# Edge pairs in twos, and one mark of TensorE for two pairs

## The chip, the cores and the metric

The program runs on one core of one Trainium2 chip. The metric is the device time of one launch in microseconds; the kernel before was timed in three runs, of which the median counts. One further execution was recorded by the hardware profiler, and all durations below are from it.

## What is computed

A node table x (6250 x 512) is normalised by rows; two branches are computed from the normalised rows xn and added to x, and a third is added to that sum.

```python
# graph branch: two products, then each node sums the rows of its neighbours
h = jax.nn.relu(xn @ W1 + b1) @ W2 + b2
gnn = h + jax.ops.segment_sum(h[dst], src, num_segments=6250)        # 100000 edges
# mix branch: linear attention with random features, then an MLP
kp, qp = prm_exp(k, w), prm_exp(q, w)                                # k, q, v from layernorm(xn)
y = (qp @ (v^T kp)^T) / (qp @ sum(kp))
y = v + y @ proj_w + proj_b
mix = y + gelu(layernorm(y) @ mlp_w1 + mlp_b1) @ mlp_w2 + mlp_b2
x = x + gnn + mix
# third branch: the half-resolution part of x goes through two small layers
ll_new = gelu(interp(haar_ll(layernorm(x))) @ fc1_w + fc1_b) @ fc2_w + fc2_b
x = x + haar_inverse(ll_new)
```

## The kernel before

The 6250 rows are cut into 25 steps of 250 rows, each step as two tiles of 125. The program runs in this order: a first phase of 25 steps (the k features and the hidden rows of the graph branch, while VectorE (DVE) sorts the edges), a turn, a second phase of 25 steps (v and q, the attention's output y), a short stretch between (BETWEEN), and one loop over v = 0 to 49. For v up to 24 that loop does the third phase, the MLP of step v. For v from 25 on it does the tail: with b = v - 25 it finishes step b, which means the graph branch's second product, the sum of the branches, and the small layers of the third branch.

The sums over edges ride along. The sorted edges are packed into 440 pairs of 2 x 125 edges. For each pair GpSimd (POOL) issues two indirect gathers (line 612) of hidden rows from HBM into a ring of 12 pairs; ScalarE (ACT) builds the one-hot matrices for four pairs at a time (eight ACTIVATE of line 1280 and one of line 1284); TensorE (PE) multiplies one-hot by gathered rows in four matmuls (lines 879, 880 twice, 882) into one of two PSUM banks by turns ("bank" and "turn_bank" in the rows); and DVE adds the bank to the accumulator of its tile (line 1745). After the last matmul of a pair PE marks the semaphore g_mm. Three engines read it: POOL before it overwrites the ring place of the pair 12 places back, ACT before it overwrites a one-hot buffer, and DVE before it adds. DVE's add marks g_add, for which PE waits before it refills the bank.

How many pairs each step takes is a list, THIRD for the loop: 7, 7 and 8 in turn over v = 0 to 23, then 8 for v = 24, then 3 a step for v = 25 to 36 and the rest. Eight pairs go with the turn, 8 with each step of the second phase, 8 with BETWEEN. Within a step `spread` cuts the count over slots that stand between the step's other products: eight slots in the second phase (one pair each), four in the loop (7 is 1, 2, 2, 2; 3 is 0, 1, 1, 1).

The engines run their own instruction queues in the order of the program. In a step v of the tail these orders are:

- PE: ll_transposes (L1075), acc_transposes (L1019), x1_opened first half (L1059), slot 0, fc1 (L1083), x1_opened second half (L1059), slot 1, fc2 (L1093), degree_transposes (L1041), slot 2, x1_products (L1027 to L1029, four times each), slot 3.
- DVE: x1_rows (L1911 to L1918, the row statistics), sums_low (L1897), the adds of slots 0 and 1, ll_rows (L1924 to L1938), out_rows (L1946, L1952), the adds of slots 2 and 3.
- POOL: gathers for every pair whose place in the ring was freed by the pairs of the steps up to v - 1, then `roots` (L621, the inverse standard deviations that ll_rows waits for), then degrees (L632).
- ACT: copies of the transposes (L1344, L1339), the gelu (L1354), the copy of the degrees (L1348), one-hot batches where due, scaled_rows (L1362), which the next x1_opened waits for.

fc2 and x1_products wait for sums_low of the same step; x1_rows waits for x1_products of the step before.

Of the kernel before, what the change touches and what calls it, by code (L numbers as in the profile page):

```python
# [11 lines left out]
P, NT = 125, 50  # L12
STEPS = NT // 2
# [5 lines left out]
PAIRS = E // 256 + NT  # L19
BP = 4  # L20
BATCHES = PAIRS // BP
RING = 3 * BP
# [55 lines left out]
def spread(count, parts):  # L78

    return [count * (i + 1) // parts - count * i // parts for i in range(parts)]  # L80


def pair_counts():

    turn, second, between = 8, [8] * STEPS, 8
    start, lag = turn + sum(second) + between, STEPS
    third = spread(PAIRS - NT + 2 - start, lag - 1)
    while start + sum(third) < PAIRS:
        third.append(min(8 if len(third) < STEPS else 3, PAIRS - start - sum(third)))
    third += [0] * (STEPS + lag - len(third))  # L90
    done = lambda v: start + sum(third[:v])
    assert done(len(third)) == PAIRS
    assert all(done(lag + u - 1) >= PAIRS - NT + 2 * u + 2 for u in range(STEPS))
    return turn, second, between, third, lag


TURN, SECOND, BETWEEN, THIRD, LAG = pair_counts()
# [28 lines left out]
def build_program(nc, d):  # L126
    ctx = ExitStack()
    with ctx:
# [186 lines left out]
        BA, BB, BC, BD, BE, BF = bank  # L315
# [224 lines left out]
        def _(pool):  # L540
# [63 lines left out]
            def gathers(end):  # L604

                for n in range(issued[0], min(end, PAIRS)):
                    if n == 0:
                        pool.wait_ge(k_mm, STEPS * 2 + 1)
                    if n >= RING:
                        pool.wait_ge(g_mm, n - RING + 2)  # L610
                    for h in (0, 1):
                        pool.indirect_dma_start(  # L612
                            out=ring[:, n % RING * 2 + h, 0:HID], out_offset=None, in_=table,
                            in_offset=bass.IndirectOffsetOnAxis(ap=row_of[:, n, h:h + 1], axis=0)
                            ).then_inc(gathered[n % RING], 16)
                issued[0] = max(issued[0], min(end, PAIRS))
# [17 lines left out]
            steps = each_step(0)  # L634
            for v in range(LAST):
                b = v - LAG
                soon = spread(THIRD[v], 4)[0] if 0 <= b + 1 < STEPS and v < STEPS else 0
                gathers(TURN + sum(SECOND) + BETWEEN + sum(THIRD[:v]) + soon + RING)
                if 0 <= b + 1 < STEPS:
                    roots(steps[b + 1])  # L640
                if b + 3 >= DEGREES and b + 3 < STEPS:
                    degrees(steps[b + 3])
# [3 lines left out]
        def _(pe):  # L646
# [4 lines left out]
            for k in range(KC):  # L651
                mm = pe.matmul(BE[:, 0:HID], mean_w[:, :], gnn1_raw[:, k, :], start=k == 0, stop=k == KC - 1)
# [213 lines left out]
            def groups(count):  # L866

                for n in range(group_at[0], group_at[0] + count):
                    if n == 0:
                        pe.wait_ge(ones_in, 2)  # L870
                    if n % BP == 0:
                        pe.wait_ge(hits, n // BP * 2 + 3)
                    pe.wait_ge(gathered[n % RING], 32 * (n // RING + 1))
                    if n >= 2:
                        pe.wait_ge(g_add, n)
                    for h in (0, 1):
                        bk, one_hot, row = (BE, BH)[n % 2], hit[n // BP % 2][:, n % BP * 2 + h, :], ring_h[:, n % RING * 2 + h]
                        if h == 0:
                            pe.matmul(bk[0:P, 0:RW], one_hot, row[:, LOW_AND_ONE], start=True, stop=False)
                        mm = pe.matmul(bk[0:P, 0:HID], one_hot, row[:, HIGH], start=False, stop=False)  # L880
                        if h == 1:
                            mm = pe.matmul(bk[0:P, 0:RW], one_hot, row[:, LOW_AND_ONE], start=False, stop=True)  # L882
                    mm.then_inc(g_mm, 1)
                group_at[0] += count

            def mlp_bias():
# [7 lines left out]
                mm.then_inc(ev("pe_mbias"), 1)  # L894

            def phase2(t, last):
                banks, counts = (BC, BD), spread(SECOND[t.u], 8)
                for m in (0, 1):
                    if t.u > 0:
                        pe.wait_ge(y_read, t.u * 2 + m)  # L900
# [202 lines left out]
            pe.wait_ge(y_read, 2 * STEPS + 1)  # L1103
            for v in range(LAST):
                a, b = v, v - LAG
                counts = spread(THIRD[v], 4)
                if a < STEPS:
                    if 0 <= b + 1:
                        acc_transposes(steps[b + 1])
# [56 lines left out]
        def _(act):  # L1166
# [104 lines left out]
            def one_hots(q):  # L1271
# [3 lines left out]
                if q == 0:  # L1275
                    act.wait_ge(k_mm, STEPS * 2 + 1)
                if q > 1:
                    act.wait_ge(g_mm, BP * (q - 1) + 1)
                for i in range(2 * BP):
                    mm = act.activation(hit[q % 2][:, i, :], iota_h[:, :], ACT.Abs,  # L1280
                                        bias=less_lane[:, q * BP + i // 2, i % 2:i % 2 + 1])
# [90 lines left out]
            act.wait_ge(ev("m1b_ok"), 1)  # L1372
            for v in range(LAST):
                a, b = v, v - LAG
                ahead, counts = TURN + sum(SECOND) + BETWEEN + sum(THIRD[:v]), spread(THIRD[v], 4)
                if 0 <= b + 1 < STEPS and a < STEPS:
                    copy_accT(steps[b + 1])
                if a + 1 < STEPS:
# [34 lines left out]
        def _(dve):  # L1413
# [319 lines left out]
            def add_groups(count):  # L1733

                for n in range(added[0], added[0] + count):
                    if n % BP == 0:
# [1 line left out]
                            pair_off[0:1, n:n + BP], engines=[mybir.EngineType.DVE], min_val=0, max_val=(NT - 1) * RW,  # L1738
                            skip_runtime_bounds_check_because="the offsets are clamped where they are written")
                        offs.update(zip(range(n, n + BP), here))  # L1740
                    dve.wait_ge(g_mm, n + 2)
                    if n > 0:
                        dve.wait_ge(g_add, n + 1)
                    dst = ACC[0:P, bass.ds(offs[n], RW)]
# [63 lines left out]
                dve.drain().then_inc(ev("m1b_ok"), 1)  # L1808

            def phase2(t, more, last):  # L1810
                counts = spread(SECOND[t.u], 8)
                own2.start(t)
                for m in (0, 1):
                    dve.wait_ge(ex, t.g * 2 + m + 2)
# [140 lines left out]
            steps = each_step(0)  # L1955
            for v in range(LAST):
                a, b = v, v - LAG
                counts = spread(THIRD[v], 4)
                if a == 2:
                    scales(EARLY, NT, "other_roots", "other_scales")  # L1960
                elif a == 3:
# [82 lines left out]
```

## Time and profile before

| | us |
|---|---|
| timed, median of 3 runs | 1737.19 (1735.87 to 1739.85) |
| profiled execution, span | 1920.7 |
| PE busy in it | 1662.6 (87%) |
| DVE, ACT, POOL busy | 1043.3, 818.4, 1036.4 |
| BETWEEN (about) | 1095 to 1115 |
| third phase, 25 steps (about) | 1115 to 1686 |
| tail | 1686 to the end |

The profiled execution was 183.5 us longer than the median of the timed runs; its durations of single instructions are read as they are, its waits with care. A row of the trace gives the start, the length, the engine, the line of the kernel, the output and the input by the program's names, and in square brackets how long the engine had been idle before and what released it. "remote" is a release that the profile cannot tie to a recorded instruction at that time.

### The profile page before, as it was taken

What the parts mean: (1) busy time and instruction counts of PE and PEld (TensorE: products, weight loads), DVE (VectorE), ACT (ScalarE), POOL (GpSimd) and SP (SyncE); (2) the same over time, 40 slices, a digit from 0 to 9 for tenths busy, and PEclk for the clock granted to TensorE, in tenths of its full rate; (3) what the DMA queues carried; (4) which work ended last, traced back from release to release, by engine and by line L of the source; (5) the groups of instructions that cost most, each with busy time, mean ns of one, the idle gap of its engine ahead of it and who ended that gap; (6) DMA issues with size and microseconds to landing.
All of it is one profiled execution on the core that took longest, in us unless ns stands there. A gap on an engine that the chain in (4) does not pass through costs nothing.

```text
span 1920.7 us, 25102 instructions
## 1 busy us (share of the span) xinstructions
PE 1662.6 (87%) x8243; PEld 1266.1 (66%) x8243; DVE 1043.3 (54%) x2340; ACT 818.4 (43%) x1892; POOL 1036.4 (54%) x1131
## 2 busy tenths in 40 slices
PE   5999999888889888988898668878988888888997
PEld 4778878776567666766676546656666566656675
DVE  5999999972344444544444322322332322458797
ACT  1235445443233344444433334535544444435643
POOL 3033443346465666666666655666666666657310
PEclk8999999998899999999999879989999899989998
DMA  5123222223255555555555544555554555445432
GB/s 178 38 77 107 86 88 96 81 85 120 88 176 159 155 153 155 154 153 155 156 153 156 160 157 139 161 152 155 163 157 148 156 153 161 155 146 183 150 125 102
DMA packets 87427, 263.63 MB, mean 137 GB/s; under 512 B 18765, under 2 KB 20813, under 8 KB 87298
## 3 DMA queue, kind: packets, MB, share of 16 engines
q0 software_dynamic: 43456, 119.44, 22.4%
q1 hardware_dynamic: 43842, 142.59, 21.8%
q8 instruction: 68, 1.11, 0.2%
q14 instruction: 61, 0.50, 0.1%
HBM read 217.15 MB, written 44.80 MB: 136 GB/s over the span
## 4 chain that ended last, share of the span: by engine, by line
PE 50%; issue 15%; DVE 13%; another core or an unknown queue 9%; ACT 8%; POOL 3%; DMA 1%; DVEq 0%; POOLq 0%; ACTq 0%
PE bank L986 10%; DVE sb_weights L1465 5%; PE bank L995 5%; PE bank L934 4%; ACT sb_weights L1280 3%; PE bank L904 2%; PE bank L905 2%; PE turn_bank L880 2%; PE bank L906 2%; PE bank L880 2%; DVE sb_step L1646 2%; PE bank L730 1%; PE bank L728 1%; PE bank L729 1%
## 5 line engine op out<-in xcount | busy, mean ns | idle before, releaser
L612 POOL DMA_INDIRECT sb_weights<-hidden_rows,sb_weights x880 | 860.3, 978 | 480.5 <-issue 223.8
L1745 DVE TENSOR_TENSOR sb_acc<-sb_acc,bank 125x257 f32 x220 | 92.6, 421 | 388.3 <-PE bank L882 138.9
L1280 ACT ACTIVATE sb_weights<-sb_const,sb_weights 128x125 f16<-128x125 f16 x880 | 266.7, 389 | 84.0 <-remote 31.6
L986 PE MATMUL bank<-sb_weights,sb_step 128*128 128x250 f32 x800 | 205.6, 416 | 79.6 <-ACT sb_weights L1190 43.0
L986 PEld LDWEIGHTS bank<-sb_weights,sb_step 128*128 128x128 f32 x800 | 165.4, 212 | 112.3 <-ACT sb_weights L1190 46.5
L1745 DVE TENSOR_TENSOR sb_acc<-sb_acc,turn_bank 125x257 f32 x220 | 92.4, 420 | 263.1 <-remote 115.7
L995 PE MATMUL bank<-sb_weights,sb_step 128*125 128x512 f32 x400 | 179.8, 592 | 1.4 <-issue 1.4
L1465 DVE TENSOR_TENSOR sb_weights<-sb_weights 128x512 f32<-128x512 f32 (+3 forms) x256 | 164.2, 683 | 3.6
L1198 ACT ACTIVATE sb_step<-sb_step 125x256 f32<-125x256 f32 x100 | 50.2, 506 | 252.5 <-DVE sb_step L1638 245.0
L728 PE MATMUL bank<-sb_w_parts,sb_x_high 128*125 128x512 f32 (+1 forms) x400 | 139.9, 350 | 3.7 <-issue 3.4
L730 PE MATMUL bank<-sb_w_parts,sb_x_low 128*125 128x512 f32 (+1 forms) x400 | 135.8, 340 | 7.2 <-issue 7.1
L1318 ACT COPY sb_step<-bank 128x500 f32<-128x500 f32 x25 | 14.4, 576 | 297.8 <-remote 279.5
L579 POOL TENSOR_SCALAR sb_const<-sb_const 125x2 f32<-125x2 f32 x25 | 10.1, 406 | 238.9 <-ACT sb_step L1182 238.9
L729 PE MATMUL bank<-sb_w_parts,sb_x_high 128*125 128x512 f32 (+1 forms) x400 | 136.0, 340 | 2.9 <-issue 2.5
L1284 ACT ACTIVATE sb_weights<-sb_weights,sb_const 128x1000 f16<-128x1000 f16 x110 | 124.1, 1128 | 3.6
L995 PEld LDWEIGHTS bank<-sb_weights,sb_step 128*125 128x125 f32 x400 | 71.1, 187 | 74.3 <-issue 74.3
L741 PE MATMUL bank<-sb_w_parts,sb_x_high 128*125 128x256 f32 (+1 forms) x300 | 102.5, 342 | 16.8 <-DVE sb_step L1646 14.2
L934 PE MATMUL bank<-sb_const,sb_step 128*125 128x512 f32 x200 | 107.0, 662 | 2.9 <-issue 2.4
L1332 ACT ACTIVATE sb_step<-bank,sb_const 128x250 f32<-128x250 f32 x100 | 41.4, 465 | 135.6 <-PE bank L986 90.2
L742 PE MATMUL bank<-sb_w_parts,sb_x_high 128*125 128x256 f32 (+1 forms) x300 | 94.7, 316 | 0.0
L743 PE MATMUL bank<-sb_w_parts,sb_x_low 128*125 128x256 f32 (+1 forms) x300 | 94.5, 315 | 0.0
L880 PE MATMUL turn_bank<-sb_weights 128*125 128x256 f16 x440 | 87.4, 277 | 6.3 <-issue 6.3
(314 smaller groups left out, 3666.5 us busy)
## 6 DMA issues: line engine op xcount, KB each, us to landing
sb_step<-x SPq DMA_DIRECT2D x63, 500.0 KB
sb_step<-x_t SPq DMA_DIRECT2D x50, 500.0 KB
sb_weights<-hidden_rows,sb_weights POOLq DMA_INDIRECT x880
y_rows<-sb_step SPq DMA_DIRECT2D x25, 500.0 KB
sb_step<-y_rows SPq DMA_DIRECT2D x25, 500.0 KB
z_rows<-sb_step SPq DMA_DIRECT2D x25, 500.0 KB
sb_step<-z_rows SPq DMA_DIRECT2D x13, 500.0 KB
out<-sb_step SPq DMA_DIRECT2D x13, 500.0 KB
```

The lines of the kernel that those rows point to most:

```text
L612: pool.indirect_dma_start(out=ring[:, n % RING * 2 + h, 0:HID], out_offset=None, in_=table, in_offset=bass.IndirectOffsetOnAxis(ap=row_of[ ...
L728: pe.matmul(bk, high, rhs(0, c), start=c == 0, stop=False)
L729: pe.matmul(bk, high, rhs(1, c), start=False, stop=False)
L730: mm = pe.matmul(bk, low, rhs(0, c), start=False, stop=c == KC - 1)
L880: mm = pe.matmul(bk[0:P, 0:HID], one_hot, row[:, HIGH], start=False, stop=False)
L934: mm = pe.matmul(banks[m][0:P, :], qpT[:, c, m * P:(m + 1) * P], pmat[:, c, :], start=False, stop=c == KH - 1)
L986: last = pe.matmul(bk[:, (c % 2) * 250:(c % 2) * 250 + 2 * P], mlp1_w[:, k, c * 128:(c + 1) * 128], hT3[:, t.s, k, :], start=k == 0, stop= ...
L995: mm = pe.matmul((BC, BD)[m][0:P, :], gT3[:, k, m * P:(m + 1) * P], mlp2_w[:, k, :], start=k == 0, stop=k == KC - 1)
L1280: mm = act.activation(hit[q % 2][:, i, :], iota_h[:, :], ACT.Abs, bias=less_lane[:, q * BP + i // 2, i % 2:i % 2 + 1])
L1284: act.activation(hit[q % 2], hit[q % 2], ACT.Relu, scale=-1.0, bias=one_c[:, 0:1]).then_inc(hits, 1)
L1465: sort_op(dve.tensor_tensor(half(target, c, lo), a, b, op))
L1745: dve.tensor_tensor(dst, dst, (BE, BH)[n % 2][0:P, 0:RW], ALU.add).then_inc(g_add, 1)
```

## The change

PE marks g_mm only after every second pair, and so pairs are dealt everywhere in twos: `in_twos` takes the place of `spread`. A step of the second phase has two pairs in every second slot; in the loop, a step of 6 pairs has 0, 2, 2, 2 in its slots and one of 8 has 2, 2, 2, 2. THIRD becomes 6, 8 and 8 in turn over v = 0 to 23, then 8, then 2 a step for v = 25 to 44 (0, 0, 0, 2). By v = 25 both kernels have done 400 pairs. The three readers of g_mm count in twos. No gather, matmul, one-hot or add is taken away.

```diff
+def in_twos(count, parts):
+    return [2 * k for k in spread(count // 2, parts)]
...
-    third = spread(PAIRS - NT + 2 - start, lag - 1)
+    third = [2 * k for k in spread((PAIRS - NT + 2 - start) // 2, lag - 1)]
     while start + sum(third) < PAIRS:
-        third.append(min(8 if len(third) < STEPS else 3, PAIRS - start - sum(third)))
+        third.append(min(8 if len(third) < STEPS else 2, PAIRS - start - sum(third)))
...
-                        pool.wait_ge(g_mm, n - RING + 2)
+                        pool.wait_ge(g_mm, (n - RING) // 2 + 2)
...
-                    mm.then_inc(g_mm, 1)
+                    if n % 2 == 1:
+                        mm.then_inc(g_mm, 1)
...
-                    act.wait_ge(g_mm, BP * (q - 1) + 1)
+                    act.wait_ge(g_mm, BP // 2 * (q - 1) + 1)
...
-                    dve.wait_ge(g_mm, n + 2)
+                    dve.wait_ge(g_mm, n // 2 + 2)
...
-                counts = spread(THIRD[v], 4)
+                counts = in_twos(THIRD[v], 4)
```

PE's queue in a step of the tail, before, from fc1 on: slot 1 stands ahead of fc2 (L1093), slot 2 behind the degree transposes (L1041).

```order
L1083 MATMUL bank<-sb_step 128x125 x4
L1059 MATMUL bank<-sb_step 125x512
L879 MATMUL turn_bank<-sb_weights 125x257
L880 MATMUL turn_bank<-sb_weights 125x256 x2
L882 MATMUL turn_bank<-sb_weights 125x257
L1093 MATMUL bank<-sb_step 125x256 x2
L1041 MATMUL bank<-sb_const,sb_step 126x125 x2
L879 MATMUL bank<-sb_weights 125x257
L880 MATMUL bank<-sb_weights 125x256 x2
L882 MATMUL bank<-sb_weights 125x257
L1027 MATMUL bank<-sb_w_parts 125x512
```

The same queue after, from the end of one step's x1_products to the next step's fc2 (the line numbers are 5 or 6 higher: L884 to L887 are the pair, L1099 is fc2):

```order
L884 MATMUL bank<-sb_weights 125x257
L885 MATMUL bank<-sb_weights 125x256 x2
L887 MATMUL bank<-sb_weights 125x257
L884 MATMUL turn_bank<-sb_weights 125x257
L885 MATMUL turn_bank<-sb_weights 125x256 x2
L887 MATMUL turn_bank<-sb_weights 125x257
L1081 MATMUL bank<-sb_const,sb_step 128x125 x2
L1025 MATMUL bank<-sb_const,sb_acc 128x125 x4
L1065 MATMUL bank<-sb_weights,sb_step 125x512
L1089 MATMUL bank<-sb_step 128x125 x4
L1065 MATMUL bank<-sb_weights,sb_step 125x512
L1099 MATMUL bank<-sb_step 125x256 x2
```

Both pairs of a step now stand at its end, behind x1_products, and none before fc2.

DVE's queue in a step of the tail, before, from sums_low (L1897) into ll_rows (L1924 on; TENSOR_LOAD and ISA belong to the adds' addresses):

```order
L1897 TENSOR_TENSOR sb_w_parts<-bank,sb_w_parts 128x500
L1745 ISA
L1745 TENSOR_TENSOR sb_acc<-sb_acc,turn_bank 125x257
L1924 SCALAR_TENSOR_TENSOR sb_step<-sb_step 125x2
L1926 TENSOR_SCALAR sb_step<-sb_step 125x2
L1927 TENSOR_SCALAR sb_step<-turn_bank,sb_step 125x512
L1929 TENSOR_SCALAR sb_step<-sb_step 125x1
```

After, from out_rows (L1952, L1958) of one step to the start of ll_rows (L1930) in the next:

```order
L1952 SCALAR_TENSOR_TENSOR sb_step<-bank,sb_step 125x256
L1958 TENSOR_TENSOR sb_step<-sb_step 125x512 x2
L1743 TENSOR_LOAD sb_const
L1751 ISA
L1751 TENSOR_TENSOR sb_acc<-sb_acc,bank 125x257
L1751 ISA
L1751 TENSOR_TENSOR sb_acc<-sb_acc,turn_bank 125x257
L1917 BN_STATS sb_const<-bank 125x6
L1917 BN_STATS sb_const<-turn_bank 125x6
L1919 TENSOR_SCALAR sb_const<-sb_const 1x1
```

The add that stood between sums_low and ll_rows is gone; both adds of a step stand ahead of x1_rows.

POOL's queue where the tail begins, before (L612 gathers, L621 roots, L632 degrees):

```order
L612 DMA sb_weights<-hidden_rows,sb_weights 128x256 x12
L621 TENSOR_TENSOR sb_step<-sb_step,sb_const 125x2
L629 COPY sb_step<-sb_const 128x125 x2
L632 COPY sb_step<-sb_acc 125x2
L612 DMA sb_weights<-hidden_rows,sb_weights 128x256 x6
```

And after:

```order
L617 DMA sb_weights<-hidden_rows,sb_weights 128x256 x12
L626 TENSOR_TENSOR sb_step<-sb_step,sb_const 125x2
L634 COPY sb_step<-sb_const 128x125 x2
L637 COPY sb_step<-sb_acc 125x2
L617 DMA sb_weights<-hidden_rows,sb_weights 128x256 x4
```

From there on four gathers instead of six stand ahead of the roots of each step, and all four wait for the one mark at the end of the step before; 14 such groups follow in place of 9.

## Rows read from the trace of the kernel before

**Rows 1.** The page, part 1: engine, busy us (share of the span), instructions

```profile
PE 1662.6 (87%) x8243; PEld 1266.1 (66%) x8243; DVE 1043.3 (54%) x2340; ACT 818.4 (43%) x1892; POOL 1036.4 (54%) x1131
```

**Rows 2.** The page, part 4: the chain that ended last, by engine

```profile
PE 50%; issue 15%; DVE 13%; another core or an unknown queue 9%; ACT 8%; POOL 3%; DMA 1%; DVEq 0%; POOLq 0%; ACTq 0%
```

**Rows 3.** The page, part 5: line, operation, count | busy, mean | idle before, releaser

```profile
L1318 ACT COPY sb_step<-bank 128x500 f32<-128x500 f32 x25 | 14.4, 576 | 297.8 <-remote 279.5
```

**Rows 4.** Timeline of a step of the third phase: start, length, engine, line [idle before]

```profile
1250.77 0.27 PE L879 MATMUL bank<-sb_weights 128*125 128x257 f16 x1
...
1251.21 0.27 PE L879 MATMUL turn_bank<-sb_weights 128*125 128x257 f16 x1
...
1257.62 0.27 PE L882 MATMUL turn_bank<-sb_weights 128*125 128x257 f16 x1
...
1263.01 0.57 ACT L1190 COPY sb_weights<-bank 128x500 f32<-128x500 f32 x1 [11.89 <-remote]
...
1263.37 0.94 POOL L612 DMA_INDIRECT sb_weights<-hidden_rows,sb_weights  x1 [2.88 <-remote]
```

**Rows 5.** Timeline of PE around one pair of the second phase

```profile
676.48 0.28 PE L882 MATMUL bank<-sb_weights 128*125 128x257 f16 x1
676.51 0.47 PE L904 MATMUL bank<-sb_w_parts,sb_x_high 128*125 128x512 f32 x1
676.83 0.39 PE L905 MATMUL bank<-sb_w_parts,sb_x_high 128*125 128x512 f32 x1
```

**Rows 6.** Busy time by stretch: PE, PEld, DVE, ACT, POOL, granted clock, DMA

```profile
1836.00:1901.00 65.00, 64.85 (x323) 47.36 (x320) 60.69 (x155) 30.15 (x63) 7.28 (x17) 1.00 0.31 124
```

**Rows 7.** Timeline of DVE: the starts of x1_rows at four steps of the tail

```profile
1711.26 0.69 DVE L1911 BATCH_NORM_STATS2 sb_const<-bank 125x6 f32<-125x512 f32 x1
1828.76 0.69 DVE L1911 BATCH_NORM_STATS2 sb_const<-bank 125x6 f32<-125x512 f32 x1
1836.28 0.69 DVE L1911 BATCH_NORM_STATS2 sb_const<-bank 125x6 f32<-125x512 f32 x1
1900.75 0.69 DVE L1911 BATCH_NORM_STATS2 sb_const<-bank 125x6 f32<-125x512 f32 x1
```

**Rows 8.** Timeline of one step of the tail with three pairs, all engines

```profile
1739.80 0.27 PE L882 MATMUL turn_bank<-sb_weights 128*125 128x257 f16 x1
1740.33 0.42 DVE L1745 TENSOR_TENSOR sb_acc<-sb_acc,turn_bank 125x257 f32 x1 [0.20 <-PE turn_bank L882]
1740.35 0.95 POOL L612 DMA_INDIRECT sb_weights<-hidden_rows,sb_weights  x1 [0.34 <-PE turn_bank L882]
1740.67 1.29 DVE L1911 BATCH_NORM_STATS2 sb_const<-bank 125x6 f32<-125x512 f32 x2
1741.60 0.95 POOL L612 DMA_INDIRECT sb_weights<-hidden_rows,sb_weights  x1 [0.30 <-issue]
1741.88 1.09 PE L1059 MATMUL bank<-sb_step 126*125 126x512 f32 x2 [1.16 <-issue]
1742.40 0.67 DVE L1897 TENSOR_TENSOR sb_w_parts<-bank,sb_w_parts 128x500 fp32r<-128x500 f32 x1
1742.62 0.72 POOL L621 TENSOR_TENSOR sb_step<-sb_step,sb_const 125x2 f32<-125x2 f32 x1
1745.00 1.02 PE L1093 MATMUL bank<-sb_step 128*125 128x256 f32 x4
1745.30 0.42 DVE L1745 TENSOR_TENSOR sb_acc<-sb_acc,bank 125x257 f32 x1 [2.22 <-PE bank L882]
1746.28 0.37 ACT L1348 COPY sb_step<-bank 126x250 f32<-126x250 f32 x1 [1.76 <-PE bank L1041]
1749.31 0.27 PE L879 MATMUL bank<-sb_weights 128*125 128x257 f16 x1
1750.18 0.41 DVE L1745 TENSOR_TENSOR sb_acc<-sb_acc,turn_bank 125x257 f32 x1
1751.72 1.09 PE L1059 MATMUL bank<-sb_weights,sb_step 126*125 126x512 f32 x2 [1.17 <-ACT sb_step L1362]
```

More of the change, by code:

```diff
@@ L86, in pair_counts @@
     start, lag = turn + sum(second) + between, STEPS
-    third = spread(PAIRS - NT + 2 - start, lag - 1)
+    third = [2 * k for k in spread((PAIRS - NT + 2 - start) // 2, lag - 1)]
     while start + sum(third) < PAIRS:
-        third.append(min(8 if len(third) < STEPS else 3, PAIRS - start - sum(third)))
+        third.append(min(8 if len(third) < STEPS else 2, PAIRS - start - sum(third)))
     third += [0] * (STEPS + lag - len(third))
     done = lambda v: start + sum(third[:v])
-    assert done(len(third)) == PAIRS
-    assert all(done(lag + u - 1) >= PAIRS - NT + 2 * u + 2 for u in range(STEPS))
+    assert done(len(third)) == PAIRS and not any(k % 2 for k in third)
+    assert all(done(lag + u - (1 if u < 2 else 2)) >= PAIRS - NT + 2 * u + 2 for u in range(STEPS))
     return turn, second, between, third, lag
@@ L636, in _ @@
                 b = v - LAG
-                soon = spread(THIRD[v], 4)[0] if 0 <= b + 1 < STEPS and v < STEPS else 0
+                soon = in_twos(THIRD[v], 4)[0] if 0 <= b + 1 < STEPS and v < STEPS else 0
                 gathers(TURN + sum(SECOND) + BETWEEN + sum(THIRD[:v]) + soon + RING)
@@ L896, in phase2 @@
             def phase2(t, last):
-                banks, counts = (BC, BD), spread(SECOND[t.u], 8)
+                banks, counts = (BC, BD), in_twos(SECOND[t.u], 8)
                 for m in (0, 1):
@@ L1374, in _ @@
                 a, b = v, v - LAG
-                ahead, counts = TURN + sum(SECOND) + BETWEEN + sum(THIRD[:v]), spread(THIRD[v], 4)
+                ahead, counts = TURN + sum(SECOND) + BETWEEN + sum(THIRD[:v]), in_twos(THIRD[v], 4)
                 if 0 <= b + 1 < STEPS and a < STEPS:
@@ L1810, in phase2 @@
             def phase2(t, more, last):
-                counts = spread(SECOND[t.u], 8)
+                counts = in_twos(SECOND[t.u], 8)
                 own2.start(t)
@@ L1957, in _ @@
                 a, b = v, v - LAG
-                counts = spread(THIRD[v], 4)
+                counts = in_twos(THIRD[v], 4)
                 if a == 2:
```

## The prediction

> **What bounds the kernel now.** The page's first part comes first: TensorE (PE) is busy for 87% of the span, so over most of the program time is what PE's queue holds [rows 1]. An average hides the stages, so the tail is read apart. Where it holds no pairs any more, PE is busy for 64.85 of 65 us and the step repeats every (1900.75 - 1836.28) / 9 = 7.16 us [rows 6, 7]. Where it holds three pairs a step, the step takes (1828.76 - 1711.26) / 12 = 9.79 us, 2.63 us more, although three pairs hold PE for only 3 x 0.44 = 1.32 us (0.44 is from one L879 to the next where two pairs follow each other) [rows 4, 7]. So in the pair steps of the tail it is waits that set the time, and there the change moves most.
>
> Then the chain: 9% of the span, about 173 us, goes to "an unknown queue" [rows 2]. In the rows this is ScalarE (ACT) waiting 279.5 us in the second phase [rows 3], and in the third a pair whose last matmul starts at 1257.62 while the engines that wait for PE go on at 1263.01 and 1263.37 [rows 4]. PE's marks arrive late there, by some 5 us. The profiled span is 1920.7 - 1737.19 = 183.5 us above the timed median, about what these waits hold, so I take the timed runs to be nearly free of them and make my sum with steps that don't show them. The tail shows none, so a difference worked out there against the profiled execution is carried to the median unchanged.
>
> **The marks themselves.** 220 of the 440 marks go. After the marked L882 at 676.48 PE begins its next matmul at 676.51 and the one after at 676.83, 0.35 us for two starts. The four starts of a pair are 0.11 apart (0.44 / 4), and 0.23 is usual between L904 and L905, so 0.34 was due without a mark [rows 4, 5]. A mark thus holds PE for 0.01 us at most: 220 x 0.01 = 2 us at best. I take 0.
>
> The Trainium skill ("TensorE: Matmul & The Clock Gate", section "The cost: per-tile semaphore tail") says that increments on matmuls serialise and gives 26.3 ns for each; worked out from that page, an estimate, 220 fewer would save 5.8 us. The row above shows at most 10 ns on PE's queue, so by the trace the page's saving does not reach the path here; by it my time would be 5.8 us lower.
>
> **Second and third phase.** The same 384 pairs stay in these 50 steps, with the same PE work (6, 8, 8 for 7, 7, 8). VectorE (DVE) and POOL learn of an even pair one pair (0.44 us) later. Behind DVE's wait stand its later rows of the step, behind POOL's the next gathers, and PE waits for both only at the next slot but one or through the ring of 12 pairs. The cover is the step's other products between slots: the next slot's last matmul starts 6.4 us after the L879 at 1251.21 [rows 4], so its first pair starts over 4 us after the mark, and from the mark to the end of two adds it takes 0.53 + 0.62 + 0.42 = 1.57 us [rows 8]. So I take 0, with 1 us either way over the phases. If that cover were gone, a step would lose some 0.4 us, 20 us in all.
>
> **BETWEEN.** Eight pairs follow each other with nothing between. So far PE fills one bank while DVE adds the other. In twos PE must wait, at three of the four seams, from the mark to the end of the first add: 0.53 + 0.42 = 0.95 us (L882 1739.80 to L1745 1740.33, and the add's length) [rows 8]. That is 2.9 us at most, and 0 if the gathers set the pace. I take 2, as twelve pairs can lie ready in the ring. The turn's eight pairs wait for the gathers that start there: 0.
>
> **The tail.** Two pairs a step for 20 steps replace three a step for 13 and one more. Three loops can set the new step; each is walked in rows 8, starting at the second pair's L882.
>
> 1. *DVE's loop*, one step: mark to add 0.53; a second add behind the first 0.62 and then x1_rows 0.34 (1740.33 to 1740.67; 0.62 is 0.42 and the 0.20 of idle); x1_rows and sums_low 2.40 (1740.67 to 1742.40 + 0.67); fc2 0.03 later; fc2 to the end of x1_products 4.31 (1745.00 to 1749.31) less the slot-2 pair that stood in it, 0.36; then the pairs, 0.44 and the second one's first three matmuls 0.33. Sum 8.64 us.
> 2. *The one-hot loop*, one step with a batch: from the degrees' copy L1348 over the batch and scaled_rows to x1_opened, 5.44 (1746.28 to 1751.72, released by L1362); from x1_opened to the next L1348, 4.40 (1741.88 to 1746.28), less the slot-1 pair, 0.44. Sum 9.40. With that pair it is 9.84, which is the step of before, 9.79. So this loop sets most steps now. A batch is due in three steps of four before and in every second one after.
> 3. *POOL's loop*, two steps: mark to gather 0.55 (1739.80 to 1740.35); four gathers of 1.25 (1740.35 to 1741.60), 5.00; roots 0.07 later and 0.75 long with their hand-over; ll_rows and out_rows 4.54 (1745.30 + 0.34 to 1750.18); the two adds 0.96; x1_rows and sums_low 2.40; fc2 0.03; to the end of x1_products 3.95; the pairs 0.77. Sum 19.02, so 9.51 a step. Before, only the last pair's two gathers follow the last mark (1740.35 to 1742.55), and they end as DVE's variances are ready: that wait is just hidden. After, the other two, 2.5 us, are not.
>
> Fourteen steps have gathers ahead of their roots: 14 x 9.51 = 133.1. Five more pair steps go at the mean of loops 1 and 2, (8.64 + 9.40) / 2 = 9.02: 45.1. Three without pairs: 3 x 7.16 = 21.5. Together 199.7 us for 22 steps. Before, the same 22 took 1900.75 - 1711.26 = 189.5 [rows 7]. The difference is **+10.2 us**. In words: each pair step gets only 0.3 to 0.8 us shorter for having two pairs instead of three, and there are six more of them, each dearer by about 2 than one without pairs.
>
> Bounds: if POOL's loop is hidden after all, 19 x 9.02 + 21.5 = 192.9, +3.4. If the five later pair steps go no faster than those with gathers, 19 x 9.51 + 21.5 = 202.2, +12.7.
>
> **Sum.** 0 (marks) + 0 (phases) + 2 (BETWEEN) + 10.2 (tail) = +12.2 us; 1737.2 + 12.2 = 1749.4, so 1749.
>
> **Rivals.** *A: the tail hides its gathers.* If POOL's loop has slack that the sum doesn't see (the step before would then have to be set by loop 2 alone, which its 9.79 allows), the tail costs +3.4 and with 0 to 2 for BETWEEN the time is 1738 to 1743. For it: no row of before shows POOL's roots late, since DVE's add of slot 1 hides them. Against it: gathers already end within 0.1 us of the variances [rows 8]. The upper half of it is slower by over 0.2%, the lower half within.
>
> *B: late marks count in the timed runs too, so the change is faster.* The mechanism: PE's marks are handed on one after another and reach ACT and DVE late [rows 3, 4]. A step of the third phase has 13 marks by the kernel's lines, 8 of them g_mm; four fewer is 31%. If a quarter of the chain's 173 us [rows 2] is in the timed runs, 43 us, and shrinks in that ratio, 13 us are gained, which cancels the tail: 1736. With a half, 27 us: 1722. It decides for faster from 16 us (12.2 and 3.5), so from about 50 us of such waits in a timed run. Against it: the whole 173 us fit into the 183.5 by which the profiled run was longer, so little is left for the timed ones. With A's tail, the smaller gain is enough: 1737 - 13 + 5 = 1729.
>
> *C: the cover in the phases fails* and each of 50 steps loses 0.4 us because a slot's two pairs now wait for two adds: +20, with the tail +32, 1769. Against it: the 4 us against 1.57 above.
>
> **How the numbers follow.** Forecast (POOL's loop sets the tail, 1744 to 1755) 0.45; A 0.22 (about half of it within 0.2%); B 0.28 (0.20 faster, 0.07 within, the rest slower); C 0.05. What a measurement of this kernel can tell from no change is about 0.2%, 3.5 us. Faster 0.21 (B, with 0.01 of A), within 0.19, slower 0.60. The range leaves out C and the stronger half of B: 1727 to 1757, the upper end by the tail's 12.7, all of BETWEEN's 2.9, and 4 for the steps' scatter, whose 9.79 lies within 0.05 of its loop only in the mean.
>
> **What would show it.** Right: with pairs the tail's steps take about 9.5 us, the roots start 2 us or more after the variances in steps with gathers and DVE waits for POOL ahead of ll_rows; 20 pair steps instead of 14; a tail of about 200 us for 22 steps. Wrong: steps of 9.0 or less with roots on time (A); or waits for "remote" that shrink by far more than half while the timed runs come down too (B); or gaps ahead of L879 in the phases that end with DVE's add (C).

## The result and the profile after

The changed kernel takes 1762.03 us (median of 4 runs, 1759.09 to 1764.98) against 1738.52 us before (4 runs): 1.0141 times as long, 95% interval 1.0125 to 1.0158, or 23.5 us more. The direction was forecast; the size was twice what was forecast and lies outside the range.

The page of the changed kernel, parts 1 and 4 (busy time by engine; the chain that ended last):

```profile
span 1760.8 us, 25102 instructions
...
PE 1609.9 (91%) x8243; PEld 1238.9 (70%) x8243; DVE 1044.7 (59%) x2340; ACT 817.8 (46%) x1892; POOL 1041.8 (59%) x1131
...
PE 47%; DVE 16%; issue 11%; POOL 10%; DMA 10%; ACT 4%; DVEq 1%; POOLq 0%; ACTq 0%
```

"An unknown queue" has gone from the chain [rows 2], and POOL now holds 10% of it where it held 3% (7% in the second recording of before, below). The span of 1760.8 us is what the timed runs take. That the first recording of before was 183.5 us too long had therefore to be looked at first: the kernel before was recorded once more (label before_again), with no edit.

> The kernel before, unchanged, recorded once more. In its first recording the span was 183.5 us above the timed median, and waits with an unknown releaser held about that much of the second and third phase; the changed kernel's recording has none. If those waits were a disturbance of that one execution, this span is near 1737 us, a step of the second phase is near 20 us and one of the third near 18.5 us, as the gathers of 8 and 7.33 pairs take (16 and 14.7 times 1.25 us). If they belong to the marks of every pair, they are here again and the span is near 1900 us. Either way 22 steps of the tail take 189.5 us.

It took 1736.97 us (one run), and its span was 1734.4. Its page and its L1318, which answers to [rows 3]:

```profile
span 1734.4 us, 25102 instructions
...
PE 59%; DVE 14%; issue 11%; POOL 7%; ACT 4%; DMA 3%; DVEq 0%; POOLq 0%; ACTq 0%
...
L1318 ACT COPY sb_step<-bank 128x500 f32<-128x500 f32 x25 | 14.4, 577 | 190.4 <-PE bank L922 190.4
```

The same copy waits in the same place, but TensorE releases it with nothing unknown between. The late marks were a disturbance of one recording and belong to neither kernel. The steps of the second phase take 20.1 us in the mean (their median is 19.3) and those of the third 19.4, near what was expected. From here on this second recording stands for before.

The starts of x1_rows at the ends of the same 22 steps of the tail as [rows 7], first the kernel before, then the changed one (start, length, engine, line):

```profile
1529.03 0.69 DVE L1911 BATCH_NORM_STATS2 sb_const<-bank 125x6 f32<-125x512 f32 x1
1714.83 0.69 DVE L1911 BATCH_NORM_STATS2 sb_const<-bank 125x6 f32<-125x512 f32 x1
```

```profile
1533.25 0.69 DVE L1917 BATCH_NORM_STATS2 sb_const<-bank 125x6 f32<-125x512 f32 x1
1740.83 0.69 DVE L1917 BATCH_NORM_STATS2 sb_const<-bank 125x6 f32<-125x512 f32 x1
```

22 steps take 185.8 us before (189.5 in the first recording) and 207.6 after: 21.8 us more. That is most of the loss; another 4.2 us between these two recordings lie ahead of these steps (1529.03 against 1533.25). The first recording's 3.7 us more fit its disturbance, for its tail has waits of an unknown releaser, which the second has not (engine, line waited for: us in total, times, longest; in its steps with pairs, 1711 to 1829):

```profile
ACT sb_step L1354 <- remote: 5.9, 2, 3.0
```

Where the tail's time goes is seen in one of its steps. The timeline of the changed kernel from the second pair's last matmul of one step to that of the next (idle time before an instruction in brackets):

```profile
1571.79 0.27 PE L887 MATMUL turn_bank<-sb_weights 128*125 128x257 f16 x1
...
1572.35 1.03 POOL L617 DMA_INDIRECT sb_weights<-hidden_rows,sb_weights  x1 [4.46 <-PE turn_bank L887]
...
1576.20 0.96 POOL L617 DMA_INDIRECT sb_weights<-hidden_rows,sb_weights  x1 [0.30 <-issue]
...
1577.16 0.75 POOL L626 TENSOR_TENSOR sb_step<-sb_step,sb_const 125x2 f32<-125x2 f32 x1
1577.85 0.19 POOL L637 COPY sb_step<-sb_acc 125x2 f32<-125x2 f32 x1
1577.94 0.16 DVE L1930 SCALAR_TENSOR_TENSOR sb_step<-sb_step 125x2 f32<-125x2 f32 x1 [2.33 <-POOL sb_step L626]
...
1578.10 0.43 PE L1047 MATMUL bank<-sb_const,sb_step 125*126 125x125 f32 x2 [0.42 <-POOL sb_step L637]
...
1581.94 0.27 PE L887 MATMUL turn_bank<-sb_weights 128*125 128x257 f16 x1
```

Read it as a ring. The mark at the end of the step (1571.79) lets GpSimd start four gathers (1572.35). Behind them in its queue stand the roots (1577.16), and behind those the copy of the degrees (1577.85). TensorE's degree transposes (L1047) wait for that copy, x1_products stand behind them, the two pairs behind those, and the next mark comes at 1581.94. The ring is 10.15 us long and closes in one step, and the chain that ended last runs round it in these steps. The waits of all these steps (engine, line waited for: us in total, times, longest):

```profile
POOL sb_weights L617 <- PE turn_bank L887: 59.1, 13, 5.9
...
DVE sb_step L1930 <- POOL sb_step L626: 30.0, 14, 2.4
...
PEld bank L1047 <- POOL sb_step L637: 16.1, 13, 1.7
...
PE bank L1047 <- POOL sb_step L637: 10.8, 13, 1.3
```

GpSimd waits for TensorE, and TensorE for GpSimd, 13 times each: that pair of rows is what a loop between two engines looks like. DVE's wait for the roots was forecast at 2 us or more and is 2.1 (30.0 / 14), but the loop over that wait is not the longest here.

### The profile page after: what moved, and what is told of

The parts are those of the page before. It is cut to its first block, busy times and chain, and to the rows that moved or that the text cites. A ratio compares the mean times of both kernels' runs of the same rounds, so it can differ in the third digit from the quotient of the medians.

```text
span 1760.8 us, 25102 instructions
## 1 busy us (share of the span) xinstructions
PE 1609.9 (91%) x8243; PEld 1238.9 (70%) x8243; DVE 1044.7 (59%) x2340; ACT 817.8 (46%) x1892; POOL 1041.8 (59%) x1131
## 4 chain that ended last, share of the span: by engine, by line
PE 47%; DVE 16%; issue 11%; POOL 10%; DMA 10%; ACT 4%; DVEq 1%; POOLq 0%; ACTq 0%
PE bank L992 9%; PE bank L1001 8%; DMA sb_step<-x_t 8%; POOL sb_weights L617 7%; DVE sb_weights L1471 6%; PE bank L910 3%; PE bank L912 3%; PE bank L911 3%; DVE sb_step L1652 3%; PE turn_bank L885 2%; PE bank L885 2%; PE bank L940 2%; DVE sb_step L1644 2%; PE turn_bank L884 1%; PE bank L884 1%
## 5 line engine op out<-in xcount | busy, mean ns | idle before, releaser
L992 PE MATMUL bank<-sb_weights,sb_step 128*128 128x250 f32 x800 | 185.0, 384 | 20.9 <-issue 19.7
L992 PEld LDWEIGHTS bank<-sb_weights,sb_step 128*128 128x128 f32 x800 | 150.5, 193 | 45.4 <-issue 27.2
L733 PE MATMUL bank<-sb_w_parts,sb_x_high 128*125 128x512 f32 (+1 forms) x400 | 135.6, 339 | 0.0
L734 PE MATMUL bank<-sb_w_parts,sb_x_high 128*125 128x512 f32 (+1 forms) x400 | 135.0, 338 | 0.0
L746 PE MATMUL bank<-sb_w_parts,sb_x_high 128*125 128x256 f32 (+1 forms) x300 | 102.5, 342 | 15.3 <-DVE sb_step L1652 12.4
L1528 DVE TENSOR_TENSOR sb_x_low<-sb_step,sb_x_high 128x1000 fp32r<-128x1000 f32 x50 | 65.4, 1309 | 79.6 <-ACT sb_x_high L1214 78.8
L840 PE MATMUL bank<-sb_step 125*128 125x256 f32 x400 | 90.8, 380 | 1.1 <-ACT sb_step L1264 1.1
L884 PE MATMUL bank<-sb_weights 128*125 128x257 f16 x220 | 61.5, 280 | 32.5 <-DVE sb_acc L1751 23.7
```

The lines of the kernel that those rows point to most:

```text
L733: pe.matmul(bk, high, rhs(0, c), start=c == 0, stop=False)
L734: pe.matmul(bk, high, rhs(1, c), start=False, stop=False)
L746: pe.matmul(outs[c], high, first, start=c == 0, stop=False)
L992: last = pe.matmul(bk[:, (c % 2) * 250:(c % 2) * 250 + 2 * P], mlp1_w[:, k, c * 128:(c + 1) * 128], hT3[:, t.s, k, :], start=k == 0, stop= ...
```

## Is the loss in the tail, or in the marks?

**phases_only** deals and marks in twos up to pair 400 and leaves the tail as it was.

```diff
-        third.append(min(8 if len(third) < STEPS else 2, PAIRS - start - sum(third)))
+        third.append(min(8 if len(third) < STEPS else 3, PAIRS - start - sum(third)))
...
-                    if n % 2 == 1:
+                    if n % 2 == 1 or n >= 400:
                         mm.then_inc(g_mm, 1)
```

> Pairs in twos with one mark for two up to pair 400; in the tail 3 pairs a step in single slots and a mark for each, as before. Theory 1 (the change's loss of 24 us is 18 in the tail and some 6 ahead of it): +6 us over before, 1744, and 22 steps of the tail in 189.5 us. Theory 2 (the marks for two cost in the phases and the tail's count of steps is nothing): +20 us or more.

1743.66 us, 1.0033 times before (1.0019 to 1.0047): some 6 us, as theory 1 has it. Its 22 steps of the tail take 187.0 us, 1.2 more than before and not the expected 189.5. So by the medians about 5 of the 24 us are lost ahead of these steps and the rest in them. A single pair of recordings tells the part ahead less well: the five that deal in twos reach the first of these steps at 1527.8 to 1538.8, three with single slots (before_again, tail_two, ring11) at 1526.9 to 1530.4.

**marks_each** keeps the changed kernel's dealing and gives every pair its mark again.

```diff
-                    if n % 2 == 1:
-                        mm.then_inc(g_mm, 1)
+                    mm.then_inc(g_mm, 1)
```

> The changed kernel with its dealing in twos, and a mark for every pair again. Theory 1: in the tail the first pair's gathers start 0.44 us earlier and the four follow each other, so each of 14 steps is 0.44 us shorter, 6 us, and outside it the ring's lead of one pair is back, 3 to 5 us: 1751 to 1753. Rival (the dealing alone costs, marks are nothing): 1762. Rival (marks cost TensorE time, as was weighed before): more than 1762, by up to 6 us.

1762.22 us, 1.0145 (1.0107 to 1.0184), the same median as with half the marks, and not the 1751 to 1753 of theory 1. So far as these intervals tell, the marks are not what was lost, nor what could have been won; the dealing is. The gain of 6 us that theory 1 expected in the tail came only in half (22 steps in 204.3 us, from 1537.63 to 1741.93), and its gain ahead of the tail did not come (1537.63 against 1533.25). For the tail its timeline shows a reason:

```profile
1575.01 1.29 DVE L1957 TENSOR_TENSOR sb_step<-sb_step 125x512 f32<-125x512 f32 x2
...
1575.24 0.28 PE L887 MATMUL bank<-sb_weights 128*125 128x257 f16 x1
1575.36 0.27 PE L884 MATMUL turn_bank<-sb_weights 128*125 128x257 f16 x1
...
1575.80 1.41 POOL L617 DMA_INDIRECT sb_weights<-hidden_rows,sb_weights  x1 [3.96 <-PE bank L887]
...
1577.51 0.96 POOL L617 DMA_INDIRECT sb_weights<-hidden_rows,sb_weights  x1 [0.30 <-issue]
...
1581.01 0.73 POOL L626 TENSOR_TENSOR sb_step<-sb_step,sb_const 125x2 f32<-125x2 f32 x1
```

The first gather does start on the first pair's mark, but takes 1.41 us instead of 1.03, so that roots follow 5.2 us after its start and not 4.8: a step of 10.0 us instead of 10.15. It starts here while VectorE is still at its two adds of L1957. The rows of L887 and L884 also price a mark on TensorE: from the marked L887 to the next matmul it takes 0.114 us here (median of 112 such places from 1000 us on), and the same 0.114 in the changed kernel behind an unmarked one (113 places).

## Is it the queue behind the gathers?

**degrees_first** moves the copy of the degrees ahead of the gathers in GpSimd's queue; **roots_first** (second diff) moves degrees and roots. The data that they read are ready by then or are waited for, and the gathers follow.

```diff
+                if b >= 0 and b + 3 >= DEGREES and b + 3 < STEPS:
+                    degrees(steps[b + 3])
                 gathers(TURN + sum(SECOND) + BETWEEN + sum(THIRD[:v]) + soon + RING)
                 if 0 <= b + 1 < STEPS:
                     roots(steps[b + 1])
-                if b + 3 >= DEGREES and b + 3 < STEPS:
+                if b < 0 and b + 3 >= DEGREES and b + 3 < STEPS:
                     degrees(steps[b + 3])
```

> The changed kernel, with the copy of the degrees ahead of the gathers in GpSimd's queue in the tail instead of behind gathers and roots. Theory 1 (one mark, four gathers, roots, degrees, degree transposes, x1_products and the next mark are one loop of 10.15 us): the loop is broken there, the steps with gathers fall from 10.1 to the 9.5 of the loop over ll_rows, 14 x 0.6 = 9 us less, 1753. Rival (the pair steps of the tail cost what they cost by their adds and one-hots): no change, 1762.

```diff
+                if b >= 0:
+                    if b + 3 >= DEGREES and b + 3 < STEPS:
+                        degrees(steps[b + 3])
+                    if b + 1 < STEPS:
+                        roots(steps[b + 1])
                 gathers(TURN + sum(SECOND) + BETWEEN + sum(THIRD[:v]) + soon + RING)
...
```

> The changed kernel, with degrees and roots ahead of the gathers in GpSimd's queue in the tail. Theory 1: no wait of a step stands behind gathers any more; the pair steps take 8.6 us without a batch of one-hots and 9.4 with one, mean 9.0, so 14 x 1.1 = 16 us less than the changed kernel and 2 more in the first step, near 1744. Rival: no change, 1762.

1753.53 us (1.0081, 1.0058 to 1.0103) and 1748.66 us (1.0063, 1.0044 to 1.0082). With the degrees ahead the loop through L1047 is gone, and steps alternate between 8.8 and 10.1 us, mean 9.45: the two-step loop over ll_rows, which the prediction had at 9.51. The chain that ended last runs round just that loop there, 18.88 us from a gather at 1599.68 to one at 1618.56. VectorE still waits for the roots, 19.0 us in 12 steps between 1540 and 1660 us:

```profile
DVE sb_step L1932 <- POOL sb_step L626: 19.0, 12, 2.4
```

With the roots ahead as well, that wait is gone, and in its place GpSimd waits for VectorE's variances, as it should:

```profile
POOL sb_step L626 <- DVE sb_step L1930: 37.2, 14, 3.2
```

The steps now take 8.6 and 9.5 in turn, the loops 1 and 2 of the prediction (8.64 and 9.40). The expected 1744 was missed by 4.7 us. Some 3 of them are in one step of 12.4 us at the start of the tail, where the copy of the degrees (1533.43) stands behind twelve gathers; the rest is not accounted for. The rival, that the steps cost what their adds and one-hots cost, would have left both at 1762.

**tail_two** asks the converse: only the tail is dealt by two a step, with single slots (0, 1, 0, 1) and single marks.

```diff
-        third.append(min(8 if len(third) < STEPS else 3, PAIRS - start - sum(third)))
+        third.append(min(8 if len(third) < STEPS else 2, PAIRS - start - sum(third)))
```

> The kernel before with 2 pairs a step in the tail instead of 3 (slots 0, 1, 0, 1), each with its mark; the rest is unchanged. Theory 1: behind the last mark of a step stand two gathers, not four, so the loop over the degrees takes 10.15 - 2.5 = 7.6 us and binds nowhere; steps with a batch of one-hots take 9.8 and those without 8.6, mean 9.2; 19 x 9.2 + 3 x 7.16 = 196 us for 22 steps, 8 to 10 us more than before: 1746 to 1748. Rival (two pairs a step by themselves bring the steps to 10.1): 1756 or more.

1743.04 us, 1.0028 (1.0011 to 1.0046), 5 us more than before; its 22 steps take 192.3 us (1530.40 to 1722.69). A step set by a batch takes 9.9 us and one without 8.0, less than the 8.6 that was expected. So of the tail's 21.8 us six or seven come from dealing two pairs a step over 20 steps, and 15 from putting both at the end of the step, with four gathers behind one mark.

## What is lost ahead of the tail?

In the second phase the changed kernel takes 20.2 us a step where the kernel before takes 19.3 (medians; 13.4 us more over 24 steps), and its third phase begins 9 us later. Two explanations were tried.

**ring11** is the kernel before with a smaller ring.

```diff
-RING = 3 * BP
+RING = 3 * BP - 1
```

> The kernel before with a ring of 11 pairs instead of 12, and nothing else. Theory P (outside the tail the stream of gathers sets the end; where the ring is full GpSimd stands still for as long as the mark it needs is late, and that time is never won back; in twos an even pair's mark is one pair later, which is one place of the ring): GpSimd's long waits at the turn and in steps 2 to 4 of the second phase grow from 9 us by 2.5 at each of the two places or a little less, 1741 to 1743. Rival Q (the 6 us outside the tail are adds and matmuls waiting for each other in the twos): 1738, as before.

1736.03 us, 1.0004 (0.9985 to 1.0023): a place of the ring is worth nothing measurable, and GpSimd's long waits did not grow (8.2 us against 9.3). Theory P falls in the form in which it was put.

**single2** is phases_only with the second phase's eight pairs in eight slots again, still with a mark for two.

```diff
-                counts = in_twos(SECOND[t.u], 8)
+                counts = spread(SECOND[t.u], 8)
```

> The kernel that deals in twos up to pair 400 and marks two at a time, with the tail as before (phases_only, 1743.7), but with the eight pairs of a step of the second phase in eight slots again; marks of the second phase still come once for two. Theory S (in the second phase VectorE adds slot 5's two behind q_rows, 0.6 us later than one, and TensorE's next two and the next step's v product wait for it, 0.3 to 0.9 us a step): the 6 us go, 1738 to 1740. Rival (the 6 us are from BETWEEN, the third phase or the rarer marks): 1744.

1740.83 us, 1.0007 (0.9989 to 1.0024): by the medians most of the loss is gone, so its place is the dealing in the second phase, though this interval and that of phases_only still touch. But theory S named the wrong cause: a step of the second phase still takes 20.1 us here, with TensorE waiting 7.5 us for adds, and no time is lost by it. The stretch between (here from the end of the last L922, the transposes of q, to the first matmul of the third phase) makes up for it, 16.7 us where the kernel before needs 28. That would fit a third phase that begins when the gathers allow, whatever the second takes. The start of gather 414 and that of the third phase's first matmul, in the kernel before, the changed kernel and single2:

```profile
985.41 0.95 POOL L612 DMA_INDIRECT sb_weights<-hidden_rows,sb_weights  x1 [0.30 <-PE turn_bank L882]
...
1013.96 0.63 PE L986 MATMUL bank<-sb_weights,sb_step 128*128 128x250 f32 x1
```

```profile
993.49 1.03 POOL L617 DMA_INDIRECT sb_weights<-hidden_rows,sb_weights  x1 [0.30 <-issue]
...
1022.85 0.62 PE L992 MATMUL bank<-sb_weights,sb_step 128*128 128x250 f32 x1
```

```profile
983.25 0.95 POOL L624 DMA_INDIRECT sb_weights<-hidden_rows,sb_weights  x1 [0.30 <-PE turn_bank L894]
...
1014.71 0.62 PE L999 MATMUL bank<-sb_weights,sb_step 128*128 128x250 f32 x1
```

28.6, 29.4 and 31.5 us: the distance moves by 3 us while the gather moves by 10. To see whether the gathers set it, **half_before** and **half_after** leave out the second gather of the pairs 12 to 399 in either kernel.

```diff
-                    for h in (0, 1):
+                    for h in (0, 1) if n < RING or n >= 400 else (0,):
                         pool.indirect_dma_start(
...
```

> The kernel before without the second gather of each pair from pair 12 to 399 (the rows of an older pair are summed there instead; everything else is done). Theory G (GpSimd's stream of gathers sets when the third phase can begin: it began 28.5 to 31.5 us after the start of gather 414 in every recording so far): the second phase stays at 19.3 a step, the stretch between shrinks from 28 us to the 17 that its own work takes, and the third phase begins 10 us or more earlier, near 1003. Rival S (TensorE and VectorE set it): it begins at 1014 as before.

> The changed kernel with the same gathers left out. Theory G: its third phase, which began at 1022.9, also begins 10 us or more earlier, and what is left between this kernel and the other of this call there is what TensorE and VectorE lose by twos in the second phase, at most 0.9 us a step. Rival S: it begins at 1023. The tail's steps with gathers stay at 10.1 us in either case, since the gathers from pair 400 on are all made.

One run each: 1693.94 and 1715.97 us, each some 46 us less than its kernel with all gathers. The first matmuls of the third phase, before and after:

```profile
985.12 0.37 PE L986 MATMUL bank<-sb_weights,sb_step 128*128 128x250 f32 x1
```

```profile
991.95 0.62 PE L992 MATMUL bank<-sb_weights,sb_step 128*128 128x250 f32 x1
```

The third phase begins 29 and 31 us earlier. What TensorE waits for ahead of it changes as well: for landing gathers in the changed kernel (999 to 1023 us), for adds alone in half_after (976 to 992):

```profile
PE turn_bank L884 <- DMA sb_weights<-hidden_rows,sb_weights: 4.8, 4, 2.6
PE bank L884 <- DMA sb_weights<-hidden_rows,sb_weights: 3.8, 2, 2.1
...
PE bank L884 <- DVE sb_acc L1751: 3.6, 4, 1.9
```

And in the kernel before, the chain that ended last comes to the third phase from gather to gather, then over the landing of one to the last pair ahead of it:

```profile
1006.73 6.28 DMA sb_weights<-hidden_rows,sb_weights
...
1013.05 0.48 PE turn_bank L879
```

So in the real kernels GpSimd's stream of gathers paces the program up to there, though GpSimd is busy for only 60% of the span and TensorE for 92%. Those shares are averages over the stages, and the pause of 0.30 us between two gathers counts as idle. In the second phase of the kernel before, the view of [rows 6] reads (TensorE 471.24 and GpSimd 362.72 of 482 us):

```profile
504.00:986.00 482.00, 471.24 (x2787) 381.30 (x2786) 274.22 (x774) 227.65 (x530) 362.72 (x371) 0.99 0.60 180
```

From gather 34 to 414 it took 493.9 us: 371.7 of issues, 114 of pauses (380 x 0.30) and 8.2 of anything else. GpSimd had no room left there, so it is the issuing that paces, though the edit of half_before takes away transfers as well. Sixteen gathers of 1.25 us are 20.0 us a step, more than the 19.3 that TensorE needs, so TensorE uses up the ring's lead and waits in BETWEEN.

With light gathers the twos' step of the second phase falls from 20.2 to 19.3 us, that of the singles: TensorE and VectorE lose little by twos there, 3.9 us over 24 steps. The stretch between takes 12.6 us for singles and 16.0 for twos, 3.4 more, near the 2.9 that the prediction worked out for its seams; with all gathers that is hidden behind them. The tail of half_after keeps its 10.1 us a step.

The gathers also tell why only 4 of the 9 us are left at the tail. From the first x1_rows to the second, where the third phase runs out, the kernel before takes 29.1 us and the changed one 25.8, but both take 20.9 with half of the gathers: the stream is waited for there once more, and 3.3 us are made good.

What remains open is why the stream is slower with twos. From gather 34 to 414 it took 500 us in the changed kernel, 500 to 502 in three others with twos, 495 in roots_first, and 490 to 497 in the five recordings with single slots. Standing still where the ring is full, in steps 2 to 4 of the second phase, explains a part. The longest such stop of the changed kernel, and the stop at the same gather (104) before, whose longest there is 2.65 us:

```profile
591.94 0.95 POOL L617 DMA_INDIRECT sb_weights<-hidden_rows,sb_weights  x1 [5.93 <-PE turn_bank L887]
```

```profile
583.76 0.95 POOL L612 DMA_INDIRECT sb_weights<-hidden_rows,sb_weights  x1 [1.96 <-PE bank L882]
```

All long stops together, from the turn on, are 13.1 against 9.3 us. They differ by some us from recording to recording of the same program (gather 104 waits 5.02 us in tail_two, which is the kernel before up to the tail), and ring11, with less room, had no more of them; but the six recordings that deal or mark in twos in the second phase have 11.7 to 17.3 us of them, the four with single pairs and marks there 6.0 to 10.1 (the first, disturbed recording left out). The rest is in gathers that last longer, 3.3 us between these two recordings. In all recordings the gathers beside which VectorE does nothing take 0.94 to 1.10 us, and all that take longer (41 to 66 a recording, up to 3.2 us) run beside an instruction of VectorE. No run here isolates that, and it does not tell twos from singles: the mean lies between 0.96 and 0.99 us in both.

## A version that is faster than both

The prediction's loop 2 says what sets most pair steps of the kernel before: the degrees' copy, the whole one-hot batch, scaled_rows, x1_opened, fc1, gelu, fc2. In its timeline ScalarE is idle for 1.5 us ahead of the gelu and 1.8 ahead of the copy, and then does a batch of 3.5 us with TensorE waiting for scaled_rows (L1362) behind it:

```profile
1568.85 0.62 ACT L1354 ACTIVATE sb_step<-bank,sb_const 128x125 f32<-128x125 f32 x2 [1.54 <-PE bank L1083]
1571.23 0.37 ACT L1348 COPY sb_step<-bank 126x250 f32<-126x250 f32 x1 [1.76 <-PE bank L1041]
1571.50 2.43 ACT L1280 ACTIVATE sb_weights<-sb_const,sb_weights 128x125 f16<-128x125 f16 x8
1573.96 1.13 ACT L1284 ACTIVATE sb_weights<-sb_weights,sb_const 128x1000 f16<-128x1000 f16 x1
1574.99 0.76 ACT L1362 ACTIVATE sb_step<-bank,sb_step 125x512 f32<-125x512 f32 x1
```

**split_hots** is the kernel before with that batch cut in three.

```diff
...
+                if due:
+                    next_hits[0] += 1
+                    act.wait_ge(g_mm, BP * (q - 1) + 1)
+                    hot_lanes(q, 0, BP)
                 if 0 <= b < STEPS:
                     tail_gelus(steps[b])
+                if due:
+                    hot_lanes(q, BP, 2 * BP)
                 if a >= STEPS and b + 3 < STEPS:
                     copy_degrees(steps[b + 3])
-                if a >= STEPS:
-                    hits_until(ahead + sum(counts[0:2]))
+                if due:
+                    hot_relu(q)
```

> The kernel before, with ScalarE's one-hot batch in the tail cut in three: four of its eight ACTIVATE ahead of the gelu, four ahead of the degrees' copy, the last one behind it. Theory (steps with a batch are set by the loop degrees' copy, batch, scaled_rows, x1_opened, fc1, gelu, fc2, which is 9.8 us long): ScalarE's idle time of 1.5 us ahead of the gelu and 1.8 ahead of the copy takes 2.5 us of the batch, the steps with a batch come down to the 8.6 of those without, 9 x 1.1 = 10 us less than before, 1728 to 1731. Rival (the steps with three pairs are set by VectorE's adds): 1738.

1728.88 us, 0.9949 of before (0.9931 to 0.9967): about 9 us faster than before and 33 faster than the changed kernel. Its ScalarE in a step with a batch:

```profile
1586.01 1.27 ACT L1274 ACTIVATE sb_weights<-sb_const,sb_weights 128x125 f16<-128x125 f16 x4
1587.29 0.62 ACT L1363 ACTIVATE sb_step<-bank,sb_const 128x125 f32<-128x125 f32 x2
1587.80 1.26 ACT L1274 ACTIVATE sb_weights<-sb_const,sb_weights 128x125 f16<-128x125 f16 x4
1589.96 0.37 ACT L1357 COPY sb_step<-bank 126x250 f32<-126x250 f32 x1 [0.90 <-PE bank L1041]
1590.22 1.13 ACT L1282 ACTIVATE sb_weights<-sb_weights,sb_const 128x1000 f16<-128x1000 f16 x1
1591.66 0.78 ACT L1371 ACTIVATE sb_weights<-bank,sb_step 125x512 f32<-125x512 f32 x1 [0.31 <-DVE sb_step L1952]
```

The four lanes fill the idle time ahead of the gelu, scaled_rows now wait for VectorE (0.31 us) and no longer for the batch, and most pair steps take 8.7 us where they took 9.8 (22 steps in 180.1 us against 185.8, and the step ahead of them 9.9 against 12.3). The edit also changes by which pair a batch comes due, so the batches fall in other steps, but there are as many of them. This also shows that loop 2 was rightly read.

## The prediction, point by point

- **The disturbance and the carry to the median.** Right for the phases: before_again has a span of 1734.4, and nothing of it is in timed runs. Rival B, that late marks count there, had no ground. "The tail shows none" was misread: two waits of ScalarE for "remote" stood in its pair steps, and the base of 189.5 us was 3.7 too long.
- **The marks, 0.** Right: 220 marks more or less give 1762.22 and 1762.03. The Trainium skill ("TensorE: Matmul & The Clock Gate", section "The cost: per-tile semaphore tail") would have 5.8 us there, worked out from its 26.3 ns, an estimate. The two medians don't show it, and their intervals are too wide to exclude it; the rows do exclude it on TensorE's queue, where the next matmul starts 0.114 us after a marked one and after an unmarked one.
- **The phases, 0 with 1 us either way.** Wrong by 5 to 6 us (phases_only). The step that failed is "over most of the program time is what PE's queue holds". The cover was worked out for TensorE and VectorE alone; that GpSimd's stream of gathers paces everything up to the third phase was missed. In the disturbed recording a step of the second phase takes 23.7 us, more than the 20.0 of its sixteen gathers, so their pace did not show there; and the 54% of the span that POOL is busy [rows 1] is an average over stages. Why the stream is slower with twos stays open. Rival C, twos waiting for adds, has the right place and the wrong cause: its 20.2 us steps cost little by themselves.
- **BETWEEN, +2.** Wrong in the real kernel (24 us against 28: it follows the gathers). The working of its seams, 2.9 us, was sound: 3.4 where gathers don't pace it.
- **The tail, +10.2.** Too small by half; measured 21.8. Loops 1 and 2 were right to 0.1 us. Loop 3, two steps over ll_rows, was also right (9.45 in degrees_first), but it isn't the longest. The failing step is "Three loops can set the new step": a fourth runs from the mark over the gathers, the roots and the *degrees'* copy to TensorE's degree transposes, and closes in one step: 10.15 us. Thirteen of the fourteen steps with gathers take that long, the first 9.5: 13 x (10.15 - 9.51) = 8.3 us; with that the sum for 22 steps is 199.7 + 8.3 = 208.0, measured 207.6. The remaining 3.7 is the base: 189.5 in the disturbed recording, 185.8 in the clean one. The order of GpSimd's queue was known and was followed to the roots, one instruction too short.
- **Rival A, that the gathers hide,** went the other way: they were more exposed than the forecast had them.

## What to carry to other kernels

When a step's order is changed, follow every instruction that stands behind the delayed one in its queue to whoever waits for it, the short copies too: here the loop over the shortest of them closed in one step of 10.15 us, while the one that was forecast took two steps of 9.45. Put what other engines wait for ahead of long work that only fills a buffer; moving two small instructions ahead of the gathers took back 13 of 24 us. An engine that is busy for 60% of the span can still be full in one stage: take its share in that stage, add the pauses between its instructions, and leave half of its work out to see whether the stage moves.

## Not expected of the hardware

One recording of the kernel before had TensorE's marks some 5 us late over two phases, 183.5 us in all, and a second recording of the same kernel had none; a trace whose span is far from the timed median is not to be read for its waits. An indirect gather's issue on GpSimd took 1.41 us instead of 1.03 when it started 0.44 us earlier, beside an add of VectorE that had just ended in the other case. In the recordings the issues run from 0.94 to 3.2 us, and those with VectorE idle beside them from 0.94 to 1.10. That VectorE's instruction is the cause was not isolated.
